# Stepping the recurrent state from unmasked products and masking it where ScalarE spreads it

### What is the reference?

```python
# layer 0: a Mamba-2 block on the group-normed image, added to the image
zxbcdt = xf @ W_in                                  # z, x, B, C, dt
xBC = silu(depthwise_conv3x3(xBC) + b_conv)
# chunks of 64 positions, 12 heads of 64 channels, 16 state rows for each head
Y_diag = einsum('bclhn,bcshn,bhcls,bcshp->bclhp', Cm, Bm, L, X)
states = einsum('bclhn,bhcl,bclhp->bchpn', Bm, decay_states, X)    # what each chunk adds
new_states = einsum('bhzc,bchpn->bzhpn', decay_chunk, states)      # state = decay * state + added
Y_off = einsum('bclhn,bchpn,bhcl->bclhp', Cm, states, state_decay_out)
y = layernorm(Y_diag + Y_off + x_inner * D) * gamma + beta
x = x + (y * silu(z)) @ W_out
# layer 1: box filters over the group-normed sum, added again
```

### What was edited?

The mask leaves VectorE. Both steps of the state read the unmasked products from PSUM (`ring`), so the state also holds cross blocks of the two heads of a pair. ScalarE's spread becomes two operations for each group of pairs, one for each head's 64 columns, each with a per-partition scale of 0 or 1 (`pair_mask`, now 96 x 2). Since the second step reads `ring`, TensorE waits at the start of a slot for the second step of the slot before; its wait on `state_gain` goes.

```diff
@@ buffers @@
-        pair_mask = sb("pair_mask", SG, P)
-        gained = sb("gained", SG, 2, SJ, P)
+        pair_mask = sb("pair_mask", SG, 2)
@@ TensorE, slot @@
                     e.wait_ge(cs_stored, s)
                     e.wait_ge(y_scaled, START + s - 1)
+                e.wait_ge(state_added, START + 2 * s)
                 if i == 0:
                     move_c(t, u)
...
-                e.wait_ge(state_gain, s)
                 e.wait_ge(a_tri_ready, s * 2 + 2)
@@ ScalarE, spread_state @@
                 for g in range(PAIR_GROUPS):
                     own = slice(g * Q, (g + 1) * Q)
-                    a = act(state_diag[own, :, :, g * P:(g + 1) * P], state[own], ACT.Copy)
+                    for half in range(2):
+                        at = g * P + half * HD
+                        a = act(state_diag[own, :, :, at:at + HD], state[own, :, :, half * HD:(half + 1) * HD], ACT.Identity,
+                                scale=pair_mask[own, half:half + 1])
                 a.then_inc(state_spread, 1)
@@ VectorE, slot @@
                 e.wait_ge(state_product, START + s + 1)
-                e.tensor_tensor(gained[:], ring_banks[0:SG, :, 0:SJ * P].rearrange("p c (j d) -> p c j d", j=SJ),
-                                pair_mask[:].unsqueeze(1).unsqueeze(1).to_broadcast([SG, 2, SJ, P]), ALU.mult).then_inc(state_gain, 1)
-                e.wait_ge(state_gain, s + 1)
                 e.wait_ge(state_added, START + 2 * s)
                 for j in range(SJ):
                     ins = e.scalar_tensor_tensor(out=state[:, 1, j], in0=state[:, 0, j], scalar=e_all[:, 0, s, j:j + 1],
-                                                 in1=gained[:, 0, j], op0=ALU.mult, op1=ALU.add)
+                                                 in1=ring[0][0:SG, j * P:(j + 1) * P], op0=ALU.mult, op1=ALU.add)
...
                 e.wait_ge(state_spread, s + 1)
                 for j in range(SJ):
                     ins = e.scalar_tensor_tensor(out=state[:, 0, j], in0=state[:, 1, j], scalar=e_all[:, 1, s, j:j + 1],
-                                                 in1=gained[:, 1, j], op0=ALU.mult, op1=ALU.add)
+                                                 in1=ring[1][0:SG, j * P:(j + 1) * P], op0=ALU.mult, op1=ALU.add)
@@ host @@
-        "pair_mask": (k[0:SG] % Q // NS == m // HD).astype(f),
+        "pair_mask": (k[0:SG] % Q // NS == m[:, 0:2]).astype(f),
```

More of the change, by code:

```diff
@@ L318, in build @@
         bc_stored = sem("bc_stored")
-        state_gain = sem("state_gain")
         state_spread = sem("state_spread")
```

### What did one profiled run look like?

One profiled execution on the slowest core, in us unless ns is written; L12 is line 12 of the kernel. 1 busy time (PEld: TensorE's weight loads), 2 busy tenths in 40 slices (PEclk: granted clock), 3 DMA queues, 4 the chain that ended last, 5 costly groups with the idle time before them and its releaser, 6 DMA issues.

```text
span 837.3 us, 17216 instructions; the slowest of 8 cores (835.6 to 837.3 us)
## 1 busy us (share of the span) xinstructions
PE 746.1 (89%) x6768; PEld 617.5 (74%) x6768; DVE 721.4 (86%) x1167; ACT 603.7 (72%) x1215; POOL 218.1 (26%) x213
## 2 busy tenths in 40 slices
PE   0399598999999999999999999999989995899995
PEld 0254486778788777877787887788777785799995
DVE  4789499999999999999999999999994643499996
ACT  0264569797977888797878888797877851588884
POOL 2004632112112221211122321112122100155655
PEclk9999798999999999999999999999999996899998
DMA  8800000000000000000000000000000001011111
GB/s 254 267 1 1 0 1 2 2 20 2 20 2 20 12 11 20 1 20 2 20 2 21 20 2 20 2 20 2 21 3 18 21 1 41 11 58 57 58 58 67
DMA packets 17776, 24.67 MB, mean 29 GB/s; under 512 B 2816, under 2 KB 14240, under 8 KB 17312
## 3 DMA queue, kind: packets, MB, share of 16 engines
q1 hardware_dynamic: 17696, 23.57, 8.8%
HBM read 17.28 MB, written 6.29 MB: 28 GB/s over the span
## 4 chain that ended last, share of the span: by engine, by line
PE 73%; ACT 12%; issue 5%; DVE 5%; DMA 2%; POOL 1%; SPq 1%; DVEq 0%; POOLq 0%; ACTq 0%
PE proj L571 13%; PE proj L523 9%; PE proj L560 8%; PE turned L805 5%; PE y_sums L680 5%; PE y_sums L690 4%; PE ring L725 3%; PE ring L815 3%; PE y_sums L815 3%; PE turned L705 3%; PE turned L579 2%; ACT y_affine L845 2%; PE proj L510 2%; PE y_sums L673 2%; ACT x_d L845 2%
## 5 line engine op out<-in xcount | busy, mean ns | idle before, releaser
L1146 DVE SCALAR_TENSOR_TENSOR conv_out<-conv_in,w_conv,conv_out 128x512 f32<-128x512 f32 x336 | 260.8, 833 | 6.0 <-ACT conv_out L845 6.0
L428 POOL TENSOR_TENSOR ln_rs<-ln_vm,minus_half 128x1 f32<-128x1 f32 x32 | 17.6, 551 | 450.9 <-DVE ln_vm L1374 450.9
L571 PE MATMUL proj<-gate,w_out 128*128 128x256 f32 x540 | 121.8, 380 | 1.0 <-DVE xb L1202 0.7
L571 PEld LDWEIGHTS proj<-gate,w_out 128*128 128x128 f32 x540 | 101.2, 190 | 15.5 <-issue 2.1
L845 ACT ACT_TABLE_LOAD x66 | 84.7, 1283 | 2.5 <-PEq L1482 1.3
L845 ACT ACTIVATE y_affine<-turned,chan 128x128 f32<-128x128 f32 x192 | 70.2, 462 | 1.4 <-PE turned L579 1.4
L845 ACT ACTIVATE gate<-proj 128x512 f32<-128x512 f32 x48 | 28.3, 589 | 59.4 <-PE proj L560 59.1
L845 ACT ACTIVATE state_diag<-state 32x512 f32<-32x512 f32 x96 | 59.8, 623 | 1.3 <-DVE state L1342 0.6
L845 ACT ACTIVATE x_d<-conv_out,d_chan 128x128 f32<-128x128 f32 x192 | 59.3, 393 | 0.0
L560 PE MATMUL proj<-xz_hi,w_z_hi 128*128 128x256 f32 x288 | 53.1, 293 | 4.3 <-issue 4.3
L680 PE MATMUL y_sums<-state_diag,cs 96*64 96x384 f32 x256 | 48.4, 499 | 8.7 <-ACT state_diag L845 8.7
(11 more groups left out here) (178 smaller groups left out, 1721.8 us busy)
## 6 DMA issues: line engine op xcount, KB each, us to landing
xb<-in_x SPq DMA_DIRECT2D x8, 768.0 KB, 13.1
xres<-in_x SPq DMA_DIRECT2D x16, 384.0 KB, 3.6
out<-gate SPq DMA_DIRECT2D x32, 192.0 KB, 1.9
gate<-in_w_xbc SPq DMA_DIRECT2D x1, 1152.0 KB, 9.7
conv_out<-in_w_z SPq DMA_DIRECT2D x1, 1152.0 KB, 10.0
w_out<-in_w_out SPq DMA_DIRECT2D x1, 1152.0 KB, 11.7
xres<-in_band_c SPq DMA_DIRECT2D x1, 220.5 KB, 2.9
mix<-in_to_group SPq DMA_DIRECT2D x2, 48.0 KB, 8.0
```

The costliest lines, as they stand in the source:

```text
L571: mm = e.matmul(proj[1][:, n * HALF:(n + 1) * HALF], w_out[:, k, m * P:(m + 1) * P], gate[:, h, k], start=(k == 0), stop=(k == ZC - 1))
L1146: e.scalar_tensor_tensor(out=acc, in0=conv_in[:, c, dy:ROWS + dy, dx:dx + W], scalar=w_conv[:, c, tap:tap + 1], in1=acc, op0=ALU.mult, op1 ...
```

### What were the times without the change?

| | |
|---|---|
| time, median of 3 runs | 839.73 us |
| the profiled execution: its time / its span | 839.13 us / 837.3 us |
| PE busy | 746.1 us (89%) |
| VectorE (DVE) busy | 721.4 us (86%) |
| ScalarE (ACT) busy | 603.7 us (72%) |
| GpSimd (POOL) busy | 218.1 us (26%) |
| chain that ended last, by engine | PE 73%, ACT 12%, issue 5%, DVE 5%, DMA 2% |
| `x_d` on ACT, 128x128, x192 | mean 393 ns |
| `state_diag` on ACT, 32x512, x96 | mean 623 ns |
| DVE on `gained`, 96x512, x32 | median 672 ns |
| DVE on `state`, 96x128, x128 | medians 341 and 346 ns |

### Did it help?

New time over old: 1.0279, so slower.

The changed kernel takes 863.42 us, the median of 4 runs; the kernel before took 839.53 us, the median of its 4. The ratio is 1.0279, with a 95% interval from 1.0265 to 1.0294: slower by 2.8%, some 23.9 us, three times the forecast loss.

What follows compares the result with a forecast made beforehand. TensorE was taken to set the pace, stalled for ScalarE. Losses in slot 2 and at the tile's end made 1.2 us a tile, 8 us over 7 tiles: 839.7 + 8 = 848, predicted as 847.5 us, range 841 to 853.

Steps and rivals of the forecast that it cites:

- the forecast loss: Whole kernel: 1.2 us for a tile, over 7 tiles 8 us, added to 839.7 us.
- What sets the pace: In the scan TensorE sets the pace, busy 69.86 of 72.50 us a tile, stalled for ScalarE, not for VectorE.
- VectorE's saving counted as nothing: Masking passes removed, 0.67 us for each slot, 32 times, 21 us busy: off the path, counted as nothing.
- The new wait nearly hidden: At a slot's start, VectorE's earlier second step of the state keeps TensorE's new wait nearly hidden.
- The length of the spread: On ScalarE, six 256-column operations about 0.40 us apart take about 2.5 us, against 1.89 for three: 0.6 us later.
- The stalls in a tile: TensorE loses 0.6 us plus 0.1 to 0.2 in slot 2, about 0.5 at the tile's end through `bc`.
- The clock: Slot 2: TensorE was to lose 0.6 us by the longer wait; the forecast had no term for its clock.

### Why was the prediction wrong?

**The main cause.** ScalarE's spread of the state into `state_diag` grew from three copies (1.89 us) to six scaled operations (2.72 us) in every slot, and TensorE waits for it. With that alone done to the kernel before, it took 863.88 us, where the whole change takes 863.42 and the kernel before 839.5. About 12 us of the loss are stalls behind ScalarE's work (spans of cores of 848.4 us with the clock kept up, against 836.1 before). About 9 us are clock: in slot 2 TensorE's idle grew from 1.28 to 2.1 or 2.2 us, and behind it TensorE was, in most tiles, granted its lower level (1.2 in place of 2.4 GHz) for part of the time: in one tile of core 4 a mean of 0.60 over 4.27 us, for work that had taken 2.65 us. With six matmuls that compute nothing put into that idle, the clock stayed at 1.00 and cores ended 9.3 us earlier (848.4 against 857.7 us).

**What sets the pace: right.** I said that TensorE sets it, stalled for ScalarE and not for VectorE. The spread alone gave the whole loss, and where VectorE lost 32 masking passes of 0.67 us, its waits for the spread rose from 16.1 to 36.8 us. I had read the pace from a window of 72.50 us that I called a tile; a tile is in fact 75.13 us from one point to the same point of the next. The reading of who waits for whom was not touched by that.

**VectorE's saving counted as nothing: nearly right.** I counted nothing for the masking passes that went. With the old three copies and a late wait, only VectorE's part of the change is left: 837.1 us, 2.4 us better than before. Tile 6 shows the largest piece of it: its end comes 71.61 us after its start instead of 72.98, since TensorE's wait for `bc`, whose convolution VectorE ends, fell from 1.32 to 0.59 us.

**The new wait nearly hidden: right for this kernel, for a weak reason.** I expected VectorE's earlier second step of the state to hide most of TensorE's new wait for it. With the wait moved down the cores ended about 1 us earlier at most (medians of 857.5 and 858.4 us). But it is hidden by the longer spread, not by an earlier VectorE: with the short spread put back it stalled TensorE 0.75 us in a tile, and the kernel took 847.0 us, against 837.1 with the short spread and the wait moved down. The stalls and the clock behind them had cost 9.9 us.

**The length of the spread: mis-sized.** I took 0.40 us from the start of one 256-column operation to the next, between those of 128 columns (0.29) and 512 (0.61), and got six in 2.5 us, 0.6 more than before. Measured were 2.72 us, 0.83 more: (2.72 - 0.49)/5 = 0.446 us apart. The neighbours I had used overlap by about 0.1 us (393 ns long, every 293 ns); the three copies themselves did not overlap at all (626 ns long, three in 1.89 us), which I had before me and did not use. Without any overlap six would take 2.95 us, so the truth lay between the two. The Trainium skill, page "ScalarE: Activation LUTs", section "What ACT_TABLE_LOAD costs", gives 186 ns and 0.833 ns for each column, and about 93 ns more for each operand that is a pointer to a column of scalars. By these figures, which are for tiles of 128 partitions, an estimate for this operation is 492 ns, and the trace has a median of 492. The same section of the Trainium skill has back-to-back operations overlap by about 93 ns, an estimate of 2.49 us for six of them; the trace has 2.72 us, and the measurement decides.

**The stalls in a tile: about right, too few tiles.** I forecast 0.7 to 0.8 us in slot 2 and 0.5 us at the tile's end; core 4 shows 0.90 us from slot 1's product with `state_diag` to slot 2's, and 0.21 + 0.39 = 0.60 us around `bc` (B and C of the next tile) and the copy of C that follows it. Slot 0, which I had called free, lost 0.16 us. Together with rests of a few hundredths that is 1.7 us for a tile without the clock; with the clock kept up by the six matmuls, a tile took 76.87 us, 1.7 above 75.13. But the sum, 1.2 us over 7 tiles (8.4, which I wrote as 8), left out the last tile, which has no work for a next one to hide the spread: TensorE waited for it 0.72, 1.21, 0.80 and 0.48 us in its four slots, against 0.39 us once before. From its move of C to its last product with `state_diag` that tile took 64.59 us where it had taken 61.59, so it lost 3.0 us; tile 0 lost another 1.9. Tile 6 lost nothing, as VectorE's saving met the loss there. So this term came to 12 or 13 us where I had 8.

**The clock: missing, and the step that failed most.** I wrote that in slot 2 TensorE "loses 0.6 us", as though a longer stall cost only its length. What it cost is seen in the slow product (2.35 instead of 1.51 us) and the slow turns (1.54 instead of 0.87) behind it: 1.62 us more for a tile on core 4. The Trainium skill, page "TensorE: Matmul & The Clock Gate", section "What's actually happening", has a gate that passes half of the pulses of TensorE's clock when the engine has been idle and all of them when it is busy; by that rule a longer stall can slow the work behind it as well. The trace agrees: 1.00 behind a stall of 1.28 us, 0.60 behind one of 2.17 us. A forecast with the right spread and the last tile would have been 852 us; of the 11 us that then remain, the six matmuls give this term 9. Where the other 2 lie was not traced. A part is that the time is that of the slowest core, which was 1.1 us above the median core before and 1.5 to 2.3 us after.

### What carries over to other kernels?

Where the engine that sets the pace is TensorE and it already stalls at one place in every tile, look at how long it idles there before lengthening what it waits for: a longer stall can take the clock of the work behind it too, and here, from 1.28 to 2.17 us, that nearly doubled the price. Moving work from a full engine to one that is busy 72% of the time is no gain if the full engine is waited for by nobody and the other one is waited for in every tile. Price a new operation from one with the same partitions and access pattern in the trace, not from a line through others, and give the price a range where there is none.

### What did the runs show of the hardware?

- The clock can fall behind a stall of 2.1 us, and it need not. In the changed kernel core 4 lost it in each of tiles 1 to 5 (78.5 us a tile). On core 2 tiles of 79.86, 76.79 and 79.84 us followed one another, with stalls of 2.10 to 2.17 us in all: in the short one the product took 1.51 us, at full pace. Over five tiles both cores lost the same, 392.3 us on core 4 and 391.7 on core 2. Behind stalls of 1.28 us the kernel before never lost it in tiles 1 to 5 of cores 0 and 4; with the three copies put back, stalls of 1.27 and 0.75 us with 1.5 us of work between them did lose it once in five tiles of core 6 and twice on core 0. What decides between two tiles with the same stall was not found.
- Filling an idle with matmuls on the identity kept the clock in every one of tiles 1 to 5, and was free where it ended before what is waited for: six took 1.60 us inside a stall of 2.2, and tiles of 76.84 to 76.87 us. Twelve took 2.94 us, and tiles of 77.5.
- VectorE's step of the state takes no longer with one operand in PSUM: medians of 331 and 336 ns, against 346 and 342 from SBUF. Its masking pass on 96x512 took 672 ns.
- Scaled operations of 32 partitions and 256 columns followed one another every 446 ns on ScalarE at a length of 492, where those of 128 partitions and 128 columns came every 293 ns at a length of 393. Whether the partitions, the pattern of three strides or the place of the output keeps them from overlapping was not tried.
